# Fusing the attention weighting, the run sums and the g rows of a graph kernel, with carries added to 125 rows each

**Profiler page.** How to read it: one execution, slowest core, us unless ns; L and a number is a source line. 1 busy time by engine, 2 the same in 40 slices (tenths; PEclk the granted TensorE clock), 3 DMA queues, 4 the chain that set the end, 5 groups by cost and what they waited for, 6 DMA issues and landing times. The chain is left out here.

```text
span 2602.7 us, 38117 instructions
## 1 busy us (share of the span) xinstructions
PE 1612.8 (62%) x7126; PEld 1292.5 (50%) x7126; DVE 2161.4 (83%) x5932; ACT 1619.1 (62%) x6733; POOL 1607.5 (62%) x1313
## 2 busy tenths in 40 slices
PE   0488789888888710000017778777777777477775
PEld 0376667676777610000015656555555556466664
DVE  5468777777777779999948999999999899798896
ACT  0377777777777700188846656666665666577775
POOL 0467776767777735000038878787787784288887
PEclk9997665656566655555556555557655555677776
DMA  7434444443443300055565666555555553343332
GB/s 170 130 112 130 130 129 125 126 126 125 130 127 121 100 13 0 26 165 168 166 173 123 158 159 156 141 148 156 145 155 143 153 151 87 99 111 107 105 108 57
DMA packets 188736, 322.35 MB, mean 124 GB/s; under 512 B 77963, under 2 KB 85609, under 8 KB 188081
## 3 DMA queue, kind: packets, MB, share of 16 engines
q1 hardware_dynamic: 101380, 231.98, 28.0%
q0 software_dynamic: 87200, 88.94, 16.8%
HBM read 167.73 MB, written 128.18 MB: 114 GB/s over the span
## 5 line engine op out<-in xcount | busy, mean ns | idle before, releaser
L845 POOL DMA_INDIRECT arena<-in_x,idx x400 | 572.4, 1431 | 153.4 <-issue 105.4
L639 PE MATMUL bank<-w_ut,arena 128*128 128x129 f32 (+1 forms) x1968 | 520.7, 411 | 0.0
L609 PE MATMUL bank<-ident,arena 128*128 128x128 f32 (+1 forms) x1184 | 271.4, 382 | 321.0 <-DVE arena L516 253.5
L639 PEld LDWEIGHTS bank<-w_ut,arena 128*128 128x128 f32 (+1 forms) x1968 | 406.0, 288 | 92.9 <-issue 84.2
L470 DVE BATCH_NORM_STATS2 norm_st<-arena 128x6 f32<-128x256 f32 (+1 forms) x1084 | 387.6, 418 | 36.7 <-DMA arena<-in_x 27.4
L548 ACT ACTIVATE arena<-arena,norm_nb,norm_r 128x128 f32<-128x128 f32 (+1 forms) x990 | 401.0, 481 | 15.3 <-DVE norm_nb L522 15.3
L625 ACT ACTIVATE arena<-bank 128x512 f32<-128x512 f32 (+1 forms) x296 | 169.9, 591 | 349.6 <-PE bank L609 333.5
L609 PEld LDWEIGHTS bank<-ident,arena 128*128 128x128 f32 (+1 forms) x1184 | 203.0, 200 | 345.5 <-DVE arena L516 253.8
L1299 POOL DMA_INDIRECT edge_feat<-x_rows,idx x200 | 304.9, 1524 | 61.0 <-issue 61.0
L1299 POOL DMA_INDIRECT edge_feat<-g_rows,idx x200 | 262.5, 1313 | 92.9 <-POOL idx L1293 47.5
L1526 POOL DMA_INDIRECT out_rows<-arena,idx x200 | 270.4, 1352 | 77.6 <-issue 72.7
(11 more groups left out here) (240 smaller groups left out, 4151.3 us busy)
## 6 DMA issues: line engine op xcount, KB each, us to landing
out_rows<-arena SPq DMA_DIRECT2D x98, 512.0 KB
arena<-c_rows SPq DMA_DIRECT2D x50, 512.0 KB, 4.0
arena<-in_x POOLq DMA_DIRECT2D x50, 512.0 KB
arena<-in_x SPq DMA_DIRECT2D x48, 512.0 KB
xs_rows<-arena SPq DMA_DIRECT2D x50, 224.0 KB
xd_rows<-arena SPq DMA_DIRECT2D x50, 224.0 KB
arena<-xd_rows SPq DMA_DIRECT2D x50, 224.0 KB
g_rows<-arena SPq DMA_DIRECT2D x50, 224.0 KB
```

The costliest lines, as they stand in the source:

```text
L609: ins = nc.tensor.transpose(bank[self.t_banks[g]][:, t * p:(t + 1) * p], rows[:, t, :], ident[0:p, 0:p])
L639: ins = nc.tensor.matmul(self.h(it, t, self.width), self.xt[par][:, t * p:(t + 1) * p], self.wx[:, 0:self.width], start=False, stop=last a ...
L845: nc.gpsimd.indirect_dma_start(out=rows2[:, p2, k * F:(k + 1) * F], out_offset=None, in_=x, in_offset=bass.IndirectOffsetOnAxis(ap=idx2[:, ...
```

**Old kernel.**

| | before |
|---|---|
| median of 3 runs | 2608.79 us |
| profiled execution, its own time | 2604.31 us |
| its span | 2602.7 us |
| TensorE (PE) busy | 1612.8 us, 62% |
| VectorE (DVE) busy | 2161.4 us, 83% |
| ScalarE (ACT) busy | 1619.1 us, 62% |
| GpSimd (POOL) busy | 1607.5 us, 62% |

**Task.**

```python
feat = (h @ W).reshape(N, HEADS, FOUT)
...
alpha = expe / denom[dst]
msg = feat[src] * alpha[:, :, None]
out = jax.ops.segment_sum(msg, dst, num_segments=N)
x = out.reshape(N, HEADS * FOUT) + bias
...
return gamma * (x - mu) * jax.lax.rsqrt(var + LN_EPS) + beta      # "g" in the kernel
```

**Change tried.** The weighting and sum stage is taken out. Each g step weights its four edge columns (125x512, edge-major), adds up the runs row by row into a ring `run5`, stores the sums to `run_rows`, and normalizes from `run5` into `gbuf`. The carry is left out of the steps; instead the one row per partition that ends its first run (`fix_idx`) is loaded again behind the steps, gets the carry, norm, gamma, beta, the x row and its norm, and is scattered over `g_rows` and `x1_rows`. Messages are treated likewise: 125 rows of `m_rows` get the carry between the message stage and the last one, where the carry adds go. In the message stage the dense layer's two transpose groups use banks 0 and 1 in the place of bank 0 twice.

```diff
+    run_dram = nc.dram_tensor("run_rows", (E, F), f32, kind="Internal").ap()
...
+                link(V.tensor_reduce(small[0:EP, 7:8], first[:, :], X, ALU.add))
+                link(V.scalar_tensor_tensor(out=small[0:EP, 15:16], in0=small[0:EP, 7:8], scalar=-1.0,
+                                            in1=sc[1][:, 0:1], op0=ALU.add, op1=ALU.add))
+                link(V.tensor_copy(fix_idx[:, :], small[0:EP, 15:16]))
...
                 xb, p, par = x_of(step.back(lag)), self.parts, step.ring(2)
+                to = xb if to_of is None else to_of(step.back(lag))
                 for t in tiles_:
                     at = self.at[n] + t
-                    ins = nc.scalar.activation(xb[:, t, :], xb[:, t, :], ACT.Identity,
+                    ins = nc.scalar.activation(to[:, t, :], xb[:, t, :], ACT.Identity,
...
-        FC = 16
-        BY_VECTOR = (0, 3, 6)
...
-            return eng.tensor_tensor(v, v, w.to_broadcast([EP, FC, EJ]), ALU.mult)
...
-                    nc.vector.tensor_tensor_scan(v, same[:, :], v, 0.0, ALU.mult, ALU.add).then_inc(s_done, 1)
...
-                nc.vector.tensor_copy(carry[:, :], bank[0][0:EP, 0:F])
...
+        gbuf, dbuf, run5 = (take(EP, U, QT * F) for _ in range(3))
+        fix5 = take(EP, 2, F)
...
+        norm5 = Norm("norm5", EP, [(lambda it: tiles(run5, it), QT, 1, EG), (lambda it: tiles(dbuf, it), QT, 3, EG)])
+
+        normf = Norm("normf", EP, [(lambda it: fix5, 2, 0, 2)])
...
+                    it = step.back(1)
+                    if it.on(EG):
+                        sp.wait_ge(s_run, QT * (it.n + 1))
+                        move_edges(sp, edge_rows(run_dram, it.n * QT, QT), tiles(run5, it), ring_run.of(it))
...
+            @block.gpsimd
+            def _(pool):
+                at = bass.IndirectOffsetOnAxis(ap=fix_idx[:, 0:1], axis=0)
+                nc.gpsimd.indirect_dma_start(out=fix5[:, 1, :], out_offset=None, in_=xd_dram, in_offset=at)\
+                    .then_inc(s_fix5, 16)
+                ring_run.wait_all(pool, EG)
+                pool.wait_ge(s_fix5, 16)
+                nc.gpsimd.indirect_dma_start(out=fix5[:, 0, :], out_offset=None, in_=run_dram, in_offset=at)\
+                    .then_inc(s_fix5, 16)
+                ring_g.wait_all(pool, EG)
+                pool.wait_ge(s_gg, EG + 1)
+                pool.wait_ge(s_fix5, 32)
+                nc.gpsimd.indirect_dma_start(out=g_dram, out_offset=at, in_=fix5[:, 0, :], in_offset=None,
+                                             bounds_check=E - 1, oob_is_err=False).then_inc(s_fix5, 16)
+                ring_out.wait_all(pool, EG)
+                pool.wait_ge(normf.s_done_v[0], 2)
+                nc.gpsimd.indirect_dma_start(out=x1_dram, out_offset=at, in_=fix5[:, 1, :], in_offset=None,
+                                             bounds_check=E - 1, oob_is_err=False).then_inc(s_fix5, 16)
+                pool.wait_ge(s_fix5, 64)
 
             @block.vector
             def _(dve):
                 V = nc.vector
 
+                def sum_run(it, t):
+
+                    j = it.n * QT + t
+                    after(dve, s_run, j)
+                    here, v = tiles(run5, it)[:, t, :], edge_feat[0:EP, bass.ds(j * F, F)]
+                    if it.known and j == 0:
+                        ins = V.tensor_copy(here, v)
+                    else:
+                        last = tiles(run5, it)[:, t - 1, :] if t else tiles(run5, it.back(1))[:, QT - 1, :]
+                        ins = V.scalar_tensor_tensor(out=here, in0=last, scalar=same[:, bass.ds(j, 1)], in1=v,
+                                                     op0=ALU.mult, op1=ALU.add)
+                    ins.then_inc(s_run, 1)
+
                 def body(it):
                     done = it.back(2)
                     g, u = tiles(gbuf, done), tiles(dbuf, done)
-                    if it.on(EG):
-                        after(dve, ring_g.of(it), ring_g.before(it))
-                        for t in range(QT):
-                            j = it.n * QT + t
-                            ins = V.scalar_tensor_tensor(out=tiles(gbuf, it)[:, t, :], in0=carry[:, :],
-                                                         scalar=first[:, bass.ds(j, 1)],
-                                                         in1=edge_feat[0:EP, bass.ds(j * F, F)], op0=ALU.mult, op1=ALU.add)
-                        ins.then_inc(s_tot, 1)
                     if it.back(1).on(EG):
-                        dve.wait_ge(s_tot, it.back(1).n + 1)
+                        dve.wait_ge(s_run, QT * (it.back(1).n + 1))
                     if it.back(3).on(EG):
                         dve.wait_ge(s_uu, it.back(3).n + 1)
                     if norm5.on(it):
                         norm5.dve_stats(dve, it)
+                    if it.on(EG):
+                        v = edge_feat[0:EP, bass.ds(it.n * QT * F, QT * F)].rearrange("p (k f) -> p k f", f=FO)
+                        w = alpha[:, bass.ds(it.n * QT * HEADS, QT * HEADS)].rearrange("p (k a) -> p k a", a=1)
+                        V.tensor_tensor(v, v, w.to_broadcast([EP, QT * HEADS, FO]), ALU.mult).then_inc(s_wt, 1)
                     if done.on(EG):
                         dve.wait_ge(norm5.s_done_a[0], done.n + 1)
                         V.tensor_tensor(g, g, bcast(bc["gamma"], EP, QT), ALU.mult).then_inc(s_gain, 1)
+                    if it.on(EG):
+                        dve.wait_ge(s_wt, it.n + 1)
+                        after(dve, ring_run.of(it), ring_run.before(it))
+                        sum_run(it, 0)
                     if norm5.on(it):
                         norm5.dve_shift(dve, it)
                     if done.on(EG):
                         dve.wait_ge(s_gain, done.n + 1)
                         V.tensor_tensor(g, g, bcast(bc["beta"], EP, QT), ALU.add).then_inc(s_gg, 1)
+                    if it.on(EG):
+                        sum_run(it, 1)
+                    if done.on(EG):
                         dve.wait_ge(ring_in.of(done), ring_in.done(done))
                         dve.wait_ge(s_gg, done.n + 1)
                         V.tensor_tensor(u, u, g, ALU.add).then_inc(s_uu, 1)
+                    if it.on(EG):
+                        sum_run(it, 2)
+                        sum_run(it, 3)
                 run_steps(dve, body, EG + 3, EG)
+
+                row, old = fix5[:, 0, :], fix5[:, 1, :]
+                dve.wait_ge(s_cy, 1)
+                dve.wait_ge(s_fix5, 32)
+                V.tensor_tensor(row, row, bank[0][0:EP, 0:F], ALU.add).then_inc(s_fixd, 1)
+                dve.wait_ge(s_fixd, 1)
+                normf.dve_stats(dve, Item(0, 0))
+                normf.dve_shift(dve, Item(0, 0))
+                normf.dve_apply(dve, Item(0, 0), 0, range(0, 1))
+                dve.wait_ge(normf.s_done_v[0], 1)
+                V.tensor_tensor(row, row, bc["gamma"][0:EP, :], ALU.mult).then_inc(s_fixd, 1)
+                dve.wait_ge(s_fixd, 2)
+                V.tensor_tensor(row, row, bc["beta"][0:EP, :], ALU.add).then_inc(s_gg, 1)
+                dve.wait_ge(s_gg, EG + 1)
+                V.tensor_tensor(old, old, row, ALU.add).then_inc(s_fixd, 1)
+                dve.wait_ge(s_fixd, 3)
+                normf.dve_stats(dve, Item(0, 1))
+                normf.dve_shift(dve, Item(0, 1))
+                normf.dve_apply(dve, Item(0, 1), 0, range(1, 2))
+
+            @block.tensor
+            def _(pe):
+                pe.wait_ge(s_run, EJ)
+                nc.tensor.matmul(bank[0][0:EP, 0:F], carry_lhs[:, :], tiles(run5, Item((EG - 1) // U, (EG - 1) % U))[:, QT - 1, :],
+                                 start=True, stop=True).then_inc(s_cy, 1)
...
-                    norm5.act_apply(act, it, 0, range(QT))
+                    g = it.back(1)
+                    if g.on(EG):
+                        after(act, ring_g.of(g), ring_g.before(g))
+                        norm5.act_apply(act, it, 0, range(QT), lambda at: tiles(gbuf, at))
...
+        dense.t_banks, dense.turns = (0, 1), 2
...
+                ring_m.wait_all(pool, EG)
+                nc.gpsimd.indirect_dma_start(
+                    out=fix6[:, :], out_offset=None, in_=m_dram,
+                    in_offset=bass.IndirectOffsetOnAxis(ap=fix_idx[:, 0:1], axis=0)).then_inc(s_fix6, 16)
+                pool.wait_ge(s_fix6, FIX_BASE + 16)
+                pool.wait_ge(s_cy6, 2)
+                nc.gpsimd.indirect_dma_start(
+                    out=m_dram, out_offset=bass.IndirectOffsetOnAxis(ap=fix_idx[:, 0:1], axis=0),
+                    in_=fix6[:, :], in_offset=None, bounds_check=E - 1, oob_is_err=False).then_inc(s_fix6, 16)
+                pool.wait_ge(s_fix6, FIX_BASE + 32)
...
-                V.tensor_copy(carry[:, :], bank[5][0:EP, 0:F])
+                dve.wait_ge(s_fix6, FIX_BASE + 16)
+                V.tensor_tensor(fix6[:, :], fix6[:, :], bank[5][0:EP, 0:F], ALU.add).then_inc(s_cy6, 1)
...
-                    if it.on(EG):
```

(47 more changed lines are left out.)

**Outcome.** The edit saved 3.4% of the run time.

The kernel takes 2519.87 us after the change (median of four runs, 2513.52 to 2529.57 us) against 2609.93 us before in the same runs. The ratio is 0.9663, 95% interval 0.9622 to 0.9704: it is faster. The execution profiled after took 2518.11 us, the one before 2604.31 us.

What follows compares the result with a forecast made beforehand. The prediction took VectorE to bound the two fused stages and GpSimd's scatters the last. Its terms, -140 - 2 + 47 + 13 = -82, and 8 us saved by the banks, led to 2518 us, range 2488 to 2545.

Steps and rivals of the forecast that it cites:

- The removed stage: Weighting and sum stage before the g stage: its removal saves about 140 us, with one barrier, taken as 2 us more.
- A g step of about 5.5 us: Fused g step on VectorE: 4.56 us becomes about 5.5 us, so 50 steps give back 47 us.
- sums that depend on each other: Running sums in the fused g step, with statistics directly after the last: 0.15 to 0.3 us more a step.
- its 0.68: Weighting over 125x512 added to each g step: 0.68 us or a little less, priced like the gamma product.
- The repair of the g rows: After the g stage: indirect loads and stores with a dependent chain of small operations on 125 rows, adding 7 us.
- The repair of 125 message rows: After the message stage: the carry correction of 125 rows, adding 6 us.
- 8 us from two transpose banks: Message stage: TensorE starts its second group earlier, which may release the gathers sooner, saving 8 us.
- Nothing in the last stage: Last stage: carry adds leave VectorE, but GpSimd's scatters hold the pace, so no change is expected.
- g steps of over 7.5 us: Fused g stage, strongest way to slower: steps wait for transfers or dependent results, time about 2627 us; slower had chance 0.02.

**Why the prediction was right in the total and wrong in five of its terms.**

The forecast was 2518 us (2488 to 2545), the time 2519.87. That it came within 2 us is luck: errors of 2 to 13 us in its terms cancel. **The main cause of the gain is the one it named**: a separate stage of VectorE work went, 140.0 us long, and the work cost only 34 us inside the g steps. With only the fused g stage put in, and the messages left as before, the kernel took 2506.62 us against 2607.01, and from the first weighting to the message stage 276.27 us against 376.64: 100 us, more than the whole change's gain.

- *The removed stage, 140 us on VectorE's path, and 2 us more for a barrier.* The 140 were right: 140.0 us from the first weighting to the first carry add. The barrier lies inside them, so the 2 us were counted twice. With all its weighting on VectorE the old stage still took 124.7 us, so 15 of the 100 us could be had by keeping GpSimd out of it, and some 85 by the rest of the fused stage. How much of the 85 belongs to the new layout alone was not run. An estimate from the rows: weighting by edges, 50 x 0.59 = 30 us, ahead of the old scans, 64 us, would make a stage of some 94 us, so about 31 of the 85 would be the layout's.
- *A g step of about 5.5 us in the place of 4.56, giving 47 us back.* Mis-sized: 5.24 us, and over the whole loop, from its first VectorE operation to the end of its last x add, 264.4 us (953.17 to 1217.60) against 230.4 (1092.15 to 1322.51), 34 us given back. The forecast added 0.15 to 0.3 us for sums that depend on each other, and 0.38 came; the weighting took 0.59 us, near its 0.68. But it read VectorE's operations as closing up in the old step and overlooked the waits behind gamma and beta, which the sums fill: 0.28 us a step was won back there.
- *The repair of the g rows (125 rows loaded again, given the carry and stored), 7 us.* Near: from the end of the last x add to the first load of the message stage 11.9 us (1217.60 to 1229.50) against 6.3 (1322.51 to 1328.82), so 5.6 us.
- *The repair of 125 message rows, 6 us.* Too low; no row stood behind the figure. From the issue of the last message store to the first load of the next stage it was 2.8 us before (2234.92 to 2237.72) and 14.4 after (2128.74 to 2143.18): 11.6 us. The load of 125 rows and their store stand one behind the other, each waiting for its landing, with nothing beside them. The rows after:

```profile
2128.74 0.76 SPq L62 DMA_DIRECT2D m_rows<-edge_feat  x2
...
2131.87 1.21 POOL L1354 DMA_INDIRECT fix<-m_rows,fix_idx  x1 [54.61 <-DMA m_rows<-edge_feat]
2135.16 0.29 DVE L1428 TENSOR_TENSOR fix<-fix,bank 125x128 f32<-125x128 f32 x1 [6.44 <-DMA fix<-m_rows,fix_idx]
2136.47 1.24 POOL L1359 DMA_INDIRECT m_rows<-fix,fix_idx  x1 [3.38 <-issue]
2143.18 1.60 SPq L62 DMA_DIRECT2D arena<-m_rows  x4
```

- *8 us from two transpose banks, by earlier gathers.* Failed. With one bank the gathers of the message stage took 841.9 us from first to last, with two 841.0. ScalarE's wait for the dense transposes fell from 182.0 to 136.6 us, and TensorE's wait for VectorE rose from 67.8 to 137.7. GpSimd, which issues the gathers, waited for TensorE 24.7 us with one bank and 17.4 with two, and its gathers took 10 us longer (one trace of each; why is open), so the loop kept its length.
- *Nothing in the last stage from 200 carry adds fewer on VectorE, because GpSimd holds its pace.* The reason held (280.6 us of scatters and 76.8 us ahead of them) and the conclusion did not: the stage grew by 8.3 us, to 373.31. Less VectorE work moved its long operations onto more of GpSimd's scatters, whose mean rose from 1352 to 1403 ns. With the carry adds put back the stage took 367.72 us and the scatters 1345 ns. The forecast asked only how much VectorE does there, not when.

In sum, the forecast's gain in the g part was 88 us and 100.3 were measured; its later terms were +6 for the repair and -8 for the banks, where +11.6, nothing and +8.3 came. That leaves about 7 us by which the message stage, its repair aside, was shorter than before (4.8 - 11.6 = -6.8). Some 3 to 6 us of that are in the gather loop, 844.6 us before (845.4 in the old kernel with all weighting on VectorE) and 838 to 842 in all four kernels with the fused g stage, whichever bank; why is open.

The way in which it would have been slower, g steps of over 7.5 us that wait for transfers or for dependent results, did not occur. In the whole g loop VectorE waited 7.0 us for the sum before, 2.1 us for a sum ahead of statistics and 0.9 us for ScalarE, and none for a transfer, at 190 GB/s.

**What to carry to other kernels.**

When a loop is bound by one engine, a separate pass of that same engine is best folded in where a dependent step can stand between two others that wait for their results; price the waits it fills as well as the work it adds. If a correction is needed in only a few rows, take it out of the loop only where the loop is bound by the engine that applies it. For the g rows 50 steps of carry adds would be 50 x 1.05 = 52 us of VectorE, by the rows before, against a repair of 5.6 us; that is an estimate, as no run kept them in the fused steps. The message carries cost a serial repair of 11.6 us and bought nothing in a loop that GpSimd bounds. And removing work from an engine that does not limit a loop can shift its other operations onto the one that does. Before dividing elementwise work between VectorE and GpSimd, look at what each takes beside the other.

**What the runs showed of the hardware.**

GpSimd's first weighting piece of 125x3200 took 10.85 us. VectorE's, which began beside it, took 17.89 us instead of 7.27, close to 10.85 + 7.27 = 18.1: it waited for nearly all of GpSimd's piece. GpSimd's second piece, behind it, took 17.7 us. Then it was the scans' turn: the first four of 48 took 10.85 to 11.22 us each, one beside each of GpSimd's last four pieces, and the other 44 began 0.49 us apart, as they do with GpSimd done. The four in the timeline before:

```profile
970.32 44.26 DVE L1130 TENSOR_TENSOR_SCAN edge_feat<-same,edge_feat 125x200 f32 x4 [0.24 <-DVE edge_feat L1123]
```

The Trainium skill, "SBUF — State Buffer", section "SBUF: two separate sides", says that the two engines share a port pair that one instruction holds to its end while the other waits, and that a VectorE instruction with two inputs in SBUF takes part in this against a GpSimd instruction that reads SBUF. This trace agrees: the weighting reads `edge_feat` and `alpha`, the scan `same` and `edge_feat`.

A GpSimd scatter of 125 rows took about 1.20 us, and 2.28 us where it began beside three VectorE operations of 125x512 that follow each other closely. Carry adds of 125x128 also ran beside scatters in the kernel before, and those that began beside one took at most 1.30 us, so it was the long operations that mattered here. What in them holds the scatter up is not shown.

The layout of the old pass had its price too: by features, at steps of 512 bytes, 7.27 us for 3200 elements a partition is 2.27 ns an element, and the weighting in the g step, by edges, takes 0.68 us for 512, or 1.33 ns. That the stride is the reason was not tried alone.
